# Other half of the tokens enters the first pass at slot 20 instead of 22, with shorter stages of the second group and own banks for its token sums

**Trace summary.** How to read it: one execution, slowest core, us unless ns; L and a number is a source line. 1 busy time by engine, 2 the same in 40 slices (tenths; PEclk the granted TensorE clock), 3 DMA queues, 4 the chain that set the end, 5 groups by cost and what they waited for, 6 DMA issues and landing times.

```text
span 1949.8 us, 26178 instructions; the slowest of 8 cores (1943.4 to 1949.8 us)
## 1 busy us (share of the span) xinstructions
PE 1895.7 (97%) x9854; PEld 949.5 (49%) x9854; DVE 687.4 (35%) x1066; ACT 296.0 (15%) x347; POOL 402.8 (21%) x662
## 2 busy tenths in 40 slices
PE   3899999999999999999999999999999999999998
PEld 2784447854444444444444444444444444444444
DVE  7464455213224446312224445521322211110225
ACT  5423213100013211100002221110001100000002
POOL 6442224300012313210002232311001111110002
PEclk9999999999999999999999999999999999999999
DMA  9996649934268656854419765784432855542443
GB/s 269 317 330 225 199 173 317 409 126 160 101 219 310 205 157 210 297 204 159 160 67 341 229 206 157 251 285 164 160 127 79 279 177 197 175 151 81 151 149 117
DMA packets 122219, 394.46 MB, mean 202 GB/s; under 512 B 51056, under 2 KB 51056, under 8 KB 104560
## 3 DMA queue, kind: packets, MB, share of 16 engines
q0 software_dynamic: 66528, 297.30, 44.4%
q1 hardware_dynamic: 55568, 95.48, 14.9%
HBM read 204.79 MB, written 33.55 MB: 122 GB/s over the span
## 4 chain that ended last, share of the span: by engine, by line
PE 94%; DMA 3%; DVE 1%; issue 1%; POOL 0%; ACT 0%; DVEq 0%; POOLq 0%; ACTq 0%; SPq 0%
PE ps L1447 30%; PE ps L1433 30%; PE ps L1478 29%; PE ps L1496 1%; DMA arena<-wu 1%; PE ps L1265 1%; PE ps L1243 1%; DMA x1sp<-arena 1%; PE ps L1300 1%; PE ps L1508 0%; DMA arena<-u 0%; PE ps L1185 0%; PE ps L1280 0%; DVE arena L1752 0%; DVE arena L1645 0%
## 5 line engine op out<-in xcount | busy, mean ns | idle before, releaser
L1447 PE MATMUL ps<-arena 128*128 128x512 bf16 (+2 forms) x3168 | 637.5, 354 | 5.1 <-DMA arena<-wu 3.1
L1433 PE MATMUL ps<-arena 128*128 128x512 bf16 (+2 forms) x3168 | 638.5, 355 | 3.9 <-DVE arena L1846 3.7
L1478 PE MATMUL ps<-arena 128*128 128x512 bf16 x2640 | 570.5, 379 | 0.0
L1433 PEld LDWEIGHTS ps<-arena 128*128 128x128 bf16 x3168 | 307.4, 98 | 302.7 <-issue 5.0
L1447 PEld LDWEIGHTS ps<-arena 128*128 128x128 bf16 x3168 | 306.8, 98 | 302.4 <-issue 6.2
L1478 PEld LDWEIGHTS ps<-arena 128*128 128x128 bf16 x2640 | 258.3, 98 | 311.3
L1846 DVE SCALAR_TENSOR_TENSOR arena<-ps,arena 128x512 bf16<-128x512 f32 (+1 forms) x198 | 136.7, 691 | 701.1 <-PE ps L1447 700.9
L1155 ACT ACTIVATE arena<-ps,arena 128x512 bf16<-128x512 f32 (+1 forms) x198 | 126.7, 640 | 1433.7 <-PE ps L1433 1433.6
L805 POOL DMA_DIRECT2D arena<-wu x198 | 111.1, 561 | 581.1 <-PE ps L1447 456.5
L1855 DVE TENSOR_SCALAR arena<-arena 128x5632 bf16<-128x5632 bf16 x60 | 97.5, 1625 | 327.5 <-DMA arena<-wd 327.5
L796 POOL DMA_DIRECT2D arena<-wg x198 | 112.8, 570 | 435.1 <-PE ps L1433 426.5
(11 more groups left out here) (164 smaller groups left out, 552.0 us busy)
## 6 DMA issues: line engine op xcount, KB each, us to landing
arena<-wg POOLq DMA_DIRECT2D x198, 512.0 KB, 4.2
arena<-wu POOLq DMA_DIRECT2D x198, 512.0 KB, 4.4
arena<-wd POOLq DMA_DIRECT2D x60, 1408.0 KB, 6.0
arena<-uprev SPq DMA_DIRECT2D x16, 1024.0 KB, 9.6
arena<-u SPq DMA_DIRECT2D x16, 1024.0 KB, 10.2
x1sp<-arena SPq DMA_DIRECT2D x16, 1024.0 KB, 5.8
arena<-x1sp SPq DMA_DIRECT2D x16, 1024.0 KB, 6.5
out<-arena SPq DMA_DIRECT2D x12, 1024.0 KB, 7.0
```

The source lines that it names most:

```text
L1433: mm = t.matmul(ffn_bank(p, 2 * i)[:, d0:c1 - c0], wgb[gb][:, kt * 128:(kt + 1) * 128], xnt[p % 2][:, kt * NTOK + c0 + d0: kt * NTOK + c1] ...
L1447: mm = t.matmul(ffn_bank(p, 2 * i + 1)[:, d0:c1 - c0], wub[ub][:, kt * 128:(kt + 1) * 128], xnt[p % 2][:, kt * NTOK + c0 + d0: kt * NTOK + ...
L1478: mm = t.matmul(s2_bank_ap(p, dg, ti), Hbuf[:, hb * NTOK + ti * 128: hb * NTOK + (ti + 1) * 128], wdp[r][:, o * 512:(o + 1) * 512], start= ...
```

**Timings so far.**

| | before |
|---|---|
| time, median of 3 | 1949.65 us (1948.69 to 1952.68) |
| profiled execution | 1951.31 us, span of its slowest core 1949.8 us |
| spans of the cores | 1943.4 to 1949.8 us, granted clock 0.993 to 0.995 |
| PE busy | 1895.7 us, 97% of the span |
| DVE, ACT, POOL busy | 687.4, 296.0, 402.8 us |
| chain that ended last | PE 94%, DMA 3%, DVE 1% |
| DMA share, 84.0 to 148.4 us (256-column slots 5 to 21) | 0.89 |
| DMA share, 148.4 to 314.0 us (512-column slots) | 0.61 |
| DMA share, 314.0 to 397.7 us (256-column slots 44 to 65) | 1.05 |

**Reference program.**

```python
def attn(u, ...):                      # 4 x 4096 x 2048, float32
    Bu = einsum('bld,nd->bln', u, B_bar)           # 32 complex states
    xs = scan(x -> Lam_bar * x + Bu)               # along the sequence
    return 2 * real(einsum('bln,dn->bld', xs, C)) + D * u

def ffn(x, ...):                       # hidden size 5632, weights (wq - 128) * scale
    return qlinear(silu(qlinear(x, wg, sg)) * qlinear(x, wu, su), wd, sd)

x = x + layernorm(attn(layernorm(x)))
x = x + layernorm(ffn(layernorm(x)))
```

**Modification.**

`ENTER` falls from 22 to 20, so the first pass has 64 slots instead of 66. For groups 1 and 2, the steps behind `FRONT` and `BACK` come in fewer slots (`A_TR`, `X_RES`, `X_ST`, `X_NM`, `X_TR`), and ScalarE applies the normalisations behind the sigmoid of the slot before (`SOON`) instead of ahead of the next one. The state product of group 1 stands one slot earlier, its second output tile too, and group 2 two to three slots earlier, as do the down-weight pieces. The token sums of group 1 use banks 7 and 6 instead of 4 and 5, which the transposes use, and the first transposes no longer wait for the sums to be folded.

```diff
-ENTER = 22
+ENTER = 20
 NS = (HB + ENTER, HB, HB, HB)
-FRONT = (None, (0, 1, 2, 3), (20, 21, 23, 24, 26, 27, 30, 31),
+FRONT = (None, (0, 1, 2, 3), (18, 19, 21, 22, 24, 25, 28, 29),
          (6, 7, 10, 11, 13, 14, 17, 18), (6, 7, 10, 11, 13, 14, 17, 18))
-BUS = (None, (4, 7), (24, 28, 30, 35), (10, 16, 17, 23), (10, 16, 17, 23))
-BACK = (None, (11, 13), (32, 35, 39, 42), (20, 23, 27, 30),
+BUS = (None, (3, 6), (22, 26, 28, 33), (10, 16, 17, 23), (10, 16, 17, 23))
+BACK = (None, (10, 13), (30, 33, 36, 39), (20, 23, 27, 30),
         (20, 23, 27, 30))
+
+SOON = (False, True, True, False, False)
+A_TR = (None, 2, 2, 3, 3)
+X_RES = (None, 3, 3, 4, 4)
+X_ST = (None, 4, 4, 5, 5)
+X_NM = (None, 5, 5, 6, 6)
+X_TR = (None, 6, 6, 8, 8)
-WD0_ISSUE = ((43, 48, 51, 54), (31, 35, 38, 41), (31, 35, 38, 41), ())
-WD0_CONV = ((48, 53, 57, 61), (35, 39, 42, 44), (35, 39, 42, 44), ())
+WD0_ISSUE = ((40, 43, 46, 48), (31, 35, 38, 41), (31, 35, 38, 41), ())
+WD0_CONV = ((44, 48, 52, 56), (35, 39, 42, 44), (35, 39, 42, 44), ())
...
     def sum_bank(q, c):
-        return ps[c] if q == 0 else ps[s5_base(q) + c % 2]
+        if q == 0:
+            return ps[c]
+        return ps[7 - c % 2] if q == 1 else ps[s5_base(q) + c % 2]
...
-            if not late:
+            if late == SOON[q]:
                 for j in range(2 * no):
-                    if s == fr[j] + 2:
+                    if s == fr[j] + (1 if late else 2):
                         apply_a(q, j)
                 for k in range(no):
-                    if s == bk[k] + 7:
+                    if s == bk[k] + (5 if late else 7):
                         apply_x(GO[q] + k)
-            else:
+            if late:
                 for j in ((2, 3) if q < QD else ()):
-                    if s == fr[j] + 3:
+                    if s == fr[j] + A_TR[q]:
                         evac_a(q, j)
                 for k in range(no if q < XQD else 0):
-                    if s == bk[k] + 8:
+                    if s == bk[k] + X_TR[q]:
                         evac_x(q, k)
...
                 for j in ((2, 3) if q < QD else ()):
-                    if s == fr[j] + 3:
-                        if j == 2:
-                            t.wait_ge(sum_ev, sums_through(blk0(q)))
+                    if s == fr[j] + A_TR[q]:
                         transposes(q, tj["a", fi0(q) + j],
                                    xn_at(q, j), a_app,
                                    fi0(q) + j + 1)
                 for k in range(no):
-                    if s == bk[k] + 8 and q < XQD:
+                    if s == bk[k] + X_TR[q] and q < XQD:
```

More of the change, by code:

```diff
@@ L83, in places @@
     for n in range(S0[-1] + NS[-1]):
-        if n < ENTER:
+        if n < 24:
             gate.append(n % 5)
             up.append(n % 5)
-        elif n < ENTER + 2:
-            gate.append(2 + n - ENTER)
-            up.append(2 + n - ENTER)
         elif n < HB:
-            gate.append((4, 0, 1)[(n - ENTER - 2) % 3])
-            up.append((4, 0, 1)[(n - ENTER - 2) % 3] if n < HB - 4
+            gate.append((4, 0, 1)[(n - 24) % 3])
+            up.append((4, 0, 1)[(n - 24) % 3] if n < HB - 4
                       else n % 2)
@@ L407, in build_program @@
         for j in (2, 3):
-            if s == FRONT[1][j] + 3:
+            if s == FRONT[1][j] + A_TR[1]:
                 tj["a", fi0(1) + j] = len(tj)
@@ L411, in build_program @@
             for k in range(GN[q]):
-                if s == BACK[q][k] + 8:
+                if s == BACK[q][k] + X_TR[q]:
                     tj["x", GO[q] + k] = len(tj)
@@ L784, in roots @@
                     rsqrt_y(GO[q] + k)
-                if s == BACK[q][k] + 5:
+                if s == BACK[q][k] + X_ST[q]:
                     rsqrt_x(GO[q] + k)
@@ L1814, in step @@
             for k in range(no):
-                if s == bk[k] + 4:
+                if s == bk[k] + X_RES[q]:
                     residual(q, k)
@@ L1818, in step @@
                     stats_y(q, k)
-                if s == bk[k] + 5:
+                if s == bk[k] + X_ST[q]:
                     stats_x(q, k)
@@ L1829, in step @@
                     norm_y(q, k)
-                if s == bk[k] + 6:
+                if s == bk[k] + X_NM[q]:
                     norm_x(q, k)
```

**Outcome.** Slower: a run takes 0.61% more time than it did.

| | before | after |
|---|---|---|
| time, median | 1951.9 us | 1963.69 us |
| ratio after to before, 95% interval | | 1.0061 (1.0050 to 1.0072) |
| profiled execution: span of the slowest core | 1949.8 us | 1961.4 us |
| mean start of the 512-column slots, 8 cores | 146.47 us | 143.15 us |
| mean length of the 512-column slots | 165.49 us (22 slots) | 189.61 us (24 slots) |

The change makes the kernel slower by 0.61%, about 12 us. The medians are over all ten runs, while ratios leave out those (one before, three after) in which the cores of a die or of both ran longer at a lower granted clock. Nearly all of the loss lies ahead of the first down product: the mean span of the eight cores grew by 12.40 us, and that product starts 11.74 us later. The means are taken from the PE timelines of all eight cores of the two profiled executions.

What follows compares the result with a forecast made beforehand. TensorE was taken as the bound, busy 97% of the span, so only first-pass waits could be won: 0.2 + 0.7 + 0.9 + 2.0 - 0.5 = 3.3 us, giving 1946.3 us, 8 times in 10 between 1941.5 and 1951.5.

Steps and rivals of the forecast that it cites:

- The stages fit slots of 3.5 us with 0.5 us of new wait: Before slot 20, the second tile's statistics, residual and normalisation must fit slots of 3.5 us; counted as 0.5 us lost.
- 0.7 us won at the token sums: First transposes' 1.3 us wait for the fold goes with own banks, but earlier sums meet input late; 0.7 us gained.
- 2.0 us less wait for up weights: Second narrow stretch: three waits, 3.1 us, shrink with two slots and one down-weight piece fewer; 2.0 us gained.
- 0.9 us less wait for the sigmoid: Wait of 1.1 us behind late evacuations mostly goes when they leave the 256-column slots; 0.9 us gained.
- The merging of slots: First pass: two hidden blocks run as one 512-token slot instead of two of 256, with gate and up; 0.2 us saved.
- The way to the other side: VectorE behind in slots 13 to 19 costs 2 us, doubled up-weight wait 3 us; about 1954.5 us; slower given 0.12.

**Why the prediction was wrong.**

The prediction said 1946.3 us, 3.3 us less than the 1949.65 us that it started from; the kernel became 0.61% (about 12 us) slower. The failed step is a term that the sum did not have: GpSimd's product with D. The sum had new waits only ahead of slot 20 (0.5 us), and put new waits in the wide, 512-column slots at nothing, without a reason.

- **The main cause, missed.** The change brings the output stages of group 2 closer together, 6 slots from a tile to the tile two behind it instead of 7, but leaves GpSimd's product with D five slots behind the earlier tile. So the product lies one slot ahead of VectorE's addition to it instead of two. GpSimd comes to it at the end of its slot and takes 4.05 us; VectorE waits 5.4 us, twice, and TensorE 2.6 us, twice. With the product moved one slot earlier, and nothing else, the changed kernel fell from a ratio of 1.0061 to 1.0021 of the kernel before, 7.8 us; with the product moved one slot later in the kernel before, that kernel rose by 0.46%, 9 us. Two thirds of the loss is this one constant.
- **Why two waits of 2.6 us cost 8.4 us.** The wide slots became 8.37 us shorter, as the mean of eight cores, when the waits went. Waits and restarts are 2 x 2.8 us. The rest is the clock: over the eight cores, 13 of the 16 such waits were followed by sixteen up matmuls in 5.30 us instead of 3.62, which is 2.7 us a core. On core 3 the granted clock was 0.50, the lower level of 1.2 GHz, from 301.0 to 303.5 us, behind a wait that ended at 299.43 us. The Trainium skill ("TensorE: Matmul & The Clock Gate", Part 1) has two levels, full and half rate, of which idle time takes the lower; the trace agrees, with 0.50 behind the wait and 1.00 again from 304 us.
- **"The stages fit slots of 3.5 us with 0.5 us of new wait": the mechanism right, the size not.** VectorE did fall behind with group 1's statistics and residuals. From the state product to the entry the changed kernel takes 54.41 us; the kernel before takes 55.15 us with one narrow slot more, that is 51.65 us in the new number. So 2.76 us were lost, not 0.5: 1.83 us before the first output transposes, 0.52 us at the scan's result, and their restarts.
- **"0.7 us won at the token sums": not won.** The fold's wait went, as said. But the sums stand one slot earlier and waited 5.9 us for ScalarE's normalised tile, and the state product came 0.92 us later than in the kernel before, counted in the same number of slots. Putting the sums one slot later did not help (ratio 1.0059): the transposes then waited 3.0 us for the next normalised tile. With the entry and group 1's slots as before, the product with D one slot earlier, and the own banks kept, the wide slots began 3.08 us sooner than in the kernel before, 2.3 us of it behind the first token sum. So the own banks alone were worth more than was counted. Between that kernel and the changed one lie 3.08 + 3.68 = 6.76 us ahead of the wide slots: 4.0 us up to the state product, where the sums and the product of group 1 stand one slot earlier, and 2.76 us behind it, where group 1's stages come in fewer slots.
- **"2.0 us less wait for up weights": 0.8 us.** As the mean of eight cores the waits were 3.7 us before and 2.9 us after. With the entry at slot 22 and the down pieces as close, they were 4.3 us.
- **"0.9 us less wait for the sigmoid": one core's wait, and misread.** The 1.1 us that the prediction put behind the late evacuations stand at 68 us, ahead of the first transposes. Behind the late evacuations the wait was 0.86 us, and of the eight cores only the profiled one had it. It is gone after the change; as a mean of the cores that is 0.1 us, and that the count fits the profiled core is luck.
- **What held.** The merging of slots saves its 0.2 us by the lengths of the slots, which the change left as they were (sixteen matmuls of 512 columns still take 3.45 us, of 256 columns 1.75 us).
- **The way to the other side.** VectorE behind in slots 13 to 19, holding back the hidden products, and twice the wait for up weights were to make 1954.5 us. VectorE fell behind, by 2.76 us, but TensorE waited at the output transposes and the scan's result and not at the hidden products; the wait for up weights fell. The largest price, in slots 36 and 39, was on neither list. The range went no higher than 1951.5 us.

What remains with the product in its place, 0.2%, lies ahead of slot 20 by the stretches (4.35 us longer there, 0.49 us shorter in all the rest). With group 1 and the entry as before as well, the ratio was 1.0007 (0.9997 to 1.0016) against 1.0021 (1.0010 to 1.0031), so the times alone do not settle it. How much of the 0.92 us ahead of the state product is the change, and how much is u arriving at another time in another execution, stays open.

**What to carry to other kernels.**

When stages are moved by tables, look for every place that is counted from a moved stage, also on engines that the diff does not touch, and compare the distance from each producer's place to its consumer's before and after. Count it from the moment at which the engine really comes to its step: here GpSimd began at the end of the slot in which the product was asked for or later, and with one free slot between, the product was ready 0.6 and 1.8 us early; with none, TensorE waited 2.6 us, twice. GpSimd was busy for a fifth of the span and still set the end. The longest wait in a list need not be the dearest: 5.9 us of waiting for a normalised tile replaced other waits for the same data, and moving it won nothing that the times show, while two waits of 2.6 us cost 8.4 us. And a list of waits is one core's: the up weights looked the same before and after on the slowest cores, and were 0.8 us less on the mean of eight.

**What had not been expected of the hardware.**

A wait of TensorE of 2.6 us can be followed by 1.68 us of loss at the lower clock or by none. In the changed kernel the product behind each of the two waits took 5.30 us on cores 0, 1, 2, 6 and 7; on cores 3, 4 and 5 it took 3.61 us behind the first and 5.30 us behind the second, after waits of the same length. The lengths of the wide slots on the eight cores fall into two groups accordingly, 188.3 to 188.7 us on cores 3, 4 and 5 and 190.2 to 190.4 us on the others. With the product one slot later in the kernel before, the first wait was 2.5 us and the product behind it was slowed on two of the eight cores, to 5.1 and 5.3 us; the second wait was 4.1 us and the product behind it was slowed on all eight, to 4.8 to 6.3 us.
